# A new instruction order on VectorE, GpSimd and the DMA queue in a token tower, and one subtraction moved from GpSimd to VectorE

## The chip, the cores and the metric

The kernel runs on one core of a Trainium2 chip. The metric is the device time of one execution in microseconds (us), the median of several runs. The core has five engines that run their own instruction streams and meet only at semaphores: TensorE (PE, matrix products), VectorE (DVE, elementwise), ScalarE (ACT, activations), GpSimd (POOL, here indirect DMAs and small elementwise work) and SyncE (SP, which here issues DMAs).

## The reference, cut to what matters

8192 tokens (32 sequences of 256) with 128 possible ids pass through an embedding, a gated convolution mixer and a feed-forward layer of width 512:

```
h  = rms_norm(proj(rms_norm(emb[ids]) ))                       # per token, 512 wide
x  = layernorm(h)
xi, gate = split(x @ w_in.T)                                    # 1024 wide each
xc = causal depthwise conv of 4 taps over xi, + conv_b
h  = h + (silu(xc) * D * silu(gate)) @ w_out.T                  # "mix", 1024 -> 512
a  = gelu(round(layernorm(h) @ W1.T / 0.1) * 0.1)               # "up", 512 -> 2048
h  = h + a @ W2.T                                               # "down", 2048 -> 512
```

Everything ahead of the convolution depends on the token's id alone, so the kernel makes tables of 128 rows (one for each of the four taps with its weight and bias, one for the gate, one for h) and fetches rows by id.

## The kernel before

After the tables and the weights are made (some 150 us), the tokens pass in 16 blocks of 512 (`NB` = 16), each of four tiles of 128 tokens (`TT` = 4, index t). TensorE works in float16, and each float32 operand is kept as a high part and a low part (value minus high part). Of the three products high x high, high x low and low x high, "up" and "down" leave out the one with the weights' low part, because those weights have none (a flag in `low_flag` decides it).

Block n means the block whose mixer output is normed, m = n+1 the block whose convolution is being made, b = n-1 the block whose "down" is being finished. For each tile the work is:

- Convolution of (m, t): GpSimd fetches four rows of 1024 numbers with indirect DMAs (`gather_z` into `zbuf[t%2]`, `gather_taps` into three `tapbuf`) and the gate (`gather_gate` into the single `gbuf`). VectorE adds the taps (`add_taps`, L593, three instructions), ScalarE takes a tanh (L458), VectorE does `silu` (L598) and `gate` (L604), ScalarE writes the float16 high part (`h_hi`, L462), and GpSimd subtracts to get the low part (`h_lo`, L335). SP turns both parts with two DMA transposes into `h_t` (`turn_h`, L234).
- Norm of (n, t): `layer_stats` on VectorE (L610 adds the residual row `resid` to the mixer's result, L613 and L615 mean and variance; L610 also releases the PSUM bank), `layer_rstd` on GpSimd (two instructions on one column, L339 and L341), `layer_norm` on VectorE (L621), `xn_hi` on ScalarE (L468), `xn_lo` on VectorE (L626), and two DMA transposes into `xn_t` (`turn_xn`, L241).
- "Up" of n: 128 matmuls (L786). ScalarE quantises and takes the gelu twice for each of eight pairs p (L472, L477, L481), VectorE subtracts (`act_lo`, L631).
- `finish` of (b, t) on VectorE (L637) reads the "down" result from PSUM, adds h, and writes `out_sb[t%2]`, which SP stores (`store`, L245).

TensorE's order in a block is fixed: mix(n, 0..3) with 96 matmuls (L771), down(b, 0..3) with 128 (L800), up(n) with 128 (L786). mix(n, t) waits for `h_turned[t]` and, from t = 2, for L610 of tile t-2. down(b, t) has two PSUM banks, so down(b, 2) waits for finish(b, 0) and down(b, 3) for finish(b, 1). up(n) waits for all four `xn_turned`.

Every engine's order is written out by hand. VectorE does `conv_and_norm` for block n while TensorE does mix and the first half of down, and `activations` during up. A wait of an instruction holds all that is behind it on its engine. What holds what around the change:

- `h_lo(m, t)` waits for `h_hi(m, t)`, which waits for `gate(m, t)`. Before, it stands in GpSimd's queue right behind `gather_gate`, so ahead of `gather_z` and of the next `layer_rstd`.
- `gather_z` of tile g waits for `h_lo` of tile g-2, which was the last reader of that half of `zbuf`.
- The float16 parts of h lie in the memory of `th`, so tanh of a tile waits for both transposes of the tile two before.
- `xn_hi(n, t)` for t >= 2 waits for both transposes of tile t-2 of `xn`.
- SP issues transposes and stores in one order, and a wait of one holds the others.

## Time and profile before

| | |
|---|---|
| median of 3 runs (1491.91 to 1516.5) | 1509.21 us |
| the profiled execution | 1517.66 us |
| its span, first to last instruction | 1515.8 us |
| busy: PE / DVE / ACT / POOL | 1295.7 / 862.6 / 593.1 / 668.4 us |
| mean granted TensorE clock | 0.928 |

The profiled execution's own time is 1.9 us more than its span and 8.5 us more than the median. Busy times are sums of instructions; a busy TensorE is not a TensorE at its peak, since matmuls overlap and their ends are modelled. The clock is the share of full speed (2.4 GHz) that was granted to TensorE, 0.5 is 1.2 GHz.

### The profile page before, as it was taken

What the parts mean: (1) busy time and instruction counts of PE and PEld (TensorE: products, weight loads), DVE (VectorE), ACT (ScalarE), POOL (GpSimd) and SP (SyncE); (2) the same over time, 40 slices, a digit from 0 to 9 for tenths busy, and PEclk for the clock granted to TensorE, in tenths of its full rate; (3) what the DMA queues carried; (4) which work ended last, traced back from release to release, by engine and by line L of the source; (5) the groups of instructions that cost most, each with busy time, mean ns of one, the idle gap of its engine ahead of it and who ended that gap; (6) DMA issues with size and microseconds to landing.
All of it is one profiled execution on the core that took longest, in us unless ns stands there. A gap on an engine that the chain in (4) does not pass through costs nothing.

```text
span 1515.8 us, 15583 instructions
## 1 busy us (share of the span) xinstructions
PE 1295.7 (85%) x5682; PEld 571.4 (38%) x5682; DVE 862.6 (57%) x862; ACT 593.1 (39%) x615; POOL 668.4 (44%) x592
## 2 busy tenths in 40 slices
PE   6132688799989898989979898989979898989999
PEld 2011233344434343434434343434434343434444
DVE  2675575475656657484656657484646657372411
ACT  1351441524425162624425162624325162624332
POOL 1673556164453717264454627273454627160100
PEclk8566879999999999999999999999999999999999
DMA  8999879677593939588584949486584929582100
GB/s 319 376 302 140 197 223 230 137 181 216 138 253 100 249 115 253 154 199 217 135 239 112 232 139 244 145 202 213 139 235 112 287 83 250 139 185 64 35 21 28
DMA packets 269131, 274.38 MB, mean 181 GB/s; under 512 B 212403, under 2 KB 212531, under 8 KB 267062
## 3 DMA queue, kind: packets, MB, share of 16 engines
q0 software_dynamic: 51200, 184.57, 39.8%
q1 hardware_dynamic: 217910, 89.57, 29.3%
q14 instruction: 13, 0.11, 0.0%
q8 instruction: 8, 0.13, 0.0%
HBM read 204.08 MB, written 19.67 MB: 148 GB/s over the span
## 4 chain that ended last, share of the span: by engine, by line
PE 49%; POOL 20%; DVE 10%; issue 7%; DMA 6%; ACT 4%; DVEq 3%; SPq 1%; ACTq 0%
PE pf L786 28%; PE py L800 18%; POOL th L335 6%; DVE zbuf L593 4%; POOL zbuf L295 4%; POOL tapbuf L295 3%; POOL rstd L341 3%; POOL gbuf L295 3%; DMA xn_t<-act 3%; DVEq L612 2%; PE pm L771 2%; DVE zbuf L604 2%; DVE zbuf L598 2%; DMA tapbuf<-tap_rows,ids 1%; ACT act L481 1%
## 5 line engine op out<-in xcount | busy, mean ns | idle before, releaser
L800 PE MATMUL py<-w2t,a_t 128*128 128x512 f16 x2048 | 480.0, 398 | 90.4 <-DVE out_sb L637 90.4
L786 PE MATMUL pf<-xn_t,w1t 128*128 128x512 f16 x2048 | 452.9, 384 | 39.5 <-DMA xn_t<-act 28.6
L771 PE MATMUL pm<-wot,h_t 128*128 128x512 f16 x1536 | 344.7, 387 | 73.1 <-DMA h_t<-th 66.0
L295 POOL DMA_INDIRECT tapbuf<-tap_rows,ids x192 | 235.7, 1228 | 276.2 <-DVE zbuf L593 227.8
L800 PEld LDWEIGHTS py<-w2t,a_t 128*128 128x128 f16 x2048 | 207.2, 102 | 360.6 <-DVE out_sb L637 97.3
L786 PEld LDWEIGHTS pf<-xn_t,w1t 128*128 128x128 f16 x2048 | 201.9, 99 | 287.8 <-issue 39.6
L631 DVE TENSOR_TENSOR a_t<-act,a_t 128x1024 f16<-128x1024 f32 x128 | 156.7, 1224 | 265.9 <-ACT act L481 265.9
L593 DVE TENSOR_TENSOR zbuf<-zbuf,tapbuf 128x1024 f32<-128x1024 f32 x192 | 250.9, 1307 | 79.1 <-DMA tapbuf<-tap_rows,ids 73.0
L771 PEld LDWEIGHTS pm<-wot,h_t 128*128 128x128 f16 x1536 | 151.3, 99 | 264.4 <-issue 47.5
L295 POOL DMA_INDIRECT gbuf<-gate_rows,ids x64 | 69.7, 1089 | 323.0 <-DVE zbuf L604 313.9
L472 ACT ACTIVATE a_t<-pf 128x1024 int16<-128x1024 f32 x128 | 131.0, 1023 | 184.3 <-PE pf L786 184.3
L468 ACT ACTIVATE act<-act 128x512 f16<-128x512 f32 x64 | 40.3, 629 | 327.8 <-DVE act L621 315.2
L458 ACT ACTIVATE th<-zbuf 128x1024 f32<-128x1024 f32 x64 | 67.2, 1050 | 222.7 <-DVE zbuf L593 222.7
L335 POOL TENSOR_TENSOR th<-zbuf,th 128x1024 f16<-128x1024 f32 x64 | 138.2, 2159 | 12.2 <-ACT th L462 10.6
L477 ACT ACTIVATE a_t<-a_t 128x1024 f16<-128x1024 int16 x128 | 135.3, 1057 | 4.1
L481 ACT ACTIVATE act<-a_t 128x1024 f32<-128x1024 int16 x128 | 133.1, 1040 | 0.0
L637 DVE SCALAR_TENSOR_TENSOR out_sb<-py,h 128x512 f32<-128x512 f32 x64 | 43.9, 686 | 143.1 <-DMA out_dram<-out_sb 74.2
L462 ACT ACTIVATE th<-zbuf 128x1024 f16<-128x1024 f32 x64 | 67.6, 1057 | 120.3 <-DVE zbuf L604 120.3
L626 DVE SCALAR_TENSOR_TENSOR act<-act 128x512 f16<-128x512 f32 x64 | 94.3, 1473 | 15.2 <-ACT act L468 15.2
L598 DVE SCALAR_TENSOR_TENSOR zbuf<-th,zbuf 128x1024 f32<-128x1024 f32 x64 | 94.5, 1476 | 13.1 <-ACT th L458 13.1
L295 POOL DMA_INDIRECT zbuf<-tap_rows,ids x64 | 84.0, 1313 | 39.0 <-DMA tap_rows<-zbuf 19.1
L604 DVE TENSOR_TENSOR zbuf<-gbuf,zbuf 128x1024 f32<-128x1024 f32 x64 | 78.2, 1222 | 3.6
(62 smaller groups left out, 383.2 us busy)
## 6 DMA issues: line engine op xcount, KB each, us to landing
out_dram<-out_sb SPq DMA_DIRECT2D x64, 256.0 KB, 6.2
a_t<-in_L_ffn_W_dram SPq DMA_DIRECT2D x8, 1024.0 KB, 10.6
w2t<-in_L_attn_w_in_dram SPq DMA_DIRECT2D x4, 1024.0 KB, 15.0
tapbuf<-tap_rows,ids POOLq DMA_INDIRECT x192, 6.9
h<-in_L_attn_conv_w_dram SPq DMA_DIRECT2D x1, 2048.0 KB, 15.7
a_t<-in_L_attn_w_out_dram SPq DMA_DIRECT2D x2, 1024.0 KB, 23.4
h_t<-th SPq DMA_TRANSPOSE x128, 5.3
xn_t<-act SPq DMA_TRANSPOSE x128, 6.2
```

The costliest lines, as they stand in the source:

```text
L295: nc.gpsimd.indirect_dma_start(out=dst, out_offset=None, in_=table, in_offset=bass.IndirectOffsetOnAxis(ap=ids[:, lag, g:g + 1], axis=0)). ...
L335: nc.gpsimd.tensor_tensor(hh[:, t % 2, 1, :], zbuf[:, t % 2, :], hh[:, t % 2, 0, :], ALU.subtract).then_inc(h_lo_done, 1)
L472: nc.scalar.activation(quant(p), pf[p % 2][:, :, :], ACT.Copy, scale=QUANT / (S_XN * S_W)).then_inc(quant_done, 1)
L477: nc.scalar.activation(a_t[:, 0, 2 * p:2 * p + 2, :], quant(p), ACT.Gelu_apprx_tanh, scale=1.0 / QUANT).then_inc(gelu_done, 1)
L481: nc.scalar.activation(act32[:, p % 2, :, :], quant(p), ACT.Gelu_apprx_tanh, scale=1.0 / QUANT).then_inc(gelu_done, 1)
L593: nc.vector.tensor_tensor(zt, zt, tapbuf[:, j - 1, :], ALU.add).then_inc(tap_added, 1)
L598: nc.vector.scalar_tensor_tensor(zt, th[:, t % 2, :], 1.0, zt, ALU.add, ALU.mult).then_inc(u_done, 1)
L604: nc.vector.tensor_tensor(zt, gbuf[:, :], zt, ALU.mult).then_inc(h_done, 1)
L631: nc.vector.tensor_tensor(a_t[:, 1, 2 * p:2 * p + 2, :], act32[:, p % 2, :, :], a_t[:, 0, 2 * p:2 * p + 2, :], ALU.subtract).then_inc(a_lo ...
L771: mm = nc.tensor.matmul(pm[t % 2][:, :], h_t[:, s, k, t * P:(t + 1) * P], wot[:, w, k, :], start=(k == 0 and s == w), stop=(k == KI - 1 an ...
L786: mm = nc.tensor.matmul(pf[p % 2][:, j, :], w1t[:, w, k, cols], xn_t[:, s, k, :], start=(k == 0 and w == s), stop=(k == KD - 1 and (w, s) ...
L800: mm = nc.tensor.matmul(py[t % 2][:, :], a_t[:, s, k, tile], w2t[:, w, k, :], start=(k == 0 and s == w), stop=(k == KF - 1 and (s, w) == p ...
```

## The change

`h_lo` is taken out of GpSimd's stream and put into VectorE's, as the same subtraction on the same operands. GpSimd keeps its fetches and `layer_rstd`. In the steady loop its order is now gate(m,1), rstd 0, z(m,2), rstd 1, gate(m,2), z(m,3), rstd 2, taps(m,3), rstd 3, gate(m,3), z(m+1,0), taps(m+1,0), gate(m+1,0), z(m+1,1), taps(m+1,1), then the four residual rows (before: ahead of taps(m+1,0)), taps(m+1,2).

VectorE's steady order is new too: stats of a tile come one place earlier, finish(b,0) stands ahead of xn_lo(n,3) and of add_taps(m,3), finish(b,1) ahead of silu(m,3), and each h_lo stands at the place that the diff shows. SP turns h tiles 2 and 3 of the next block behind the first two stores, where before tiles 0 to 2 stood among the transposes of xn and tile 3 behind the first store. `layer_norm` from tile 2 on waits for `xn_lo` of tile t-2 instead of `xn_hi`; both stand ahead of it on VectorE or are done by then.

```diff
             for n in range(1, NB):
                 for t in range(TT):
-                    if n + 1 < NB and t < TT - 1:
+                    if n + 1 < NB and t < 2:
                         turn_h(n + 1, t)
                     turn_xn(n, t)
                 for t in range(TT):
                     store(n - 1, t)
-                    if n + 1 < NB and t == 0:
-                        turn_h(n + 1, TT - 1)
+                    if n + 1 < NB and t < 2:
+                        turn_h(n + 1, t + 2)
...
-            def h_lo(m, t):
-                pool.wait_ge(h_hi_done, TT * m + t + 1)
-                nc.gpsimd.tensor_tensor(hh[:, t % 2, 1, :], zbuf[:, t % 2, :], hh[:, t % 2, 0, :], ALU.subtract).then_inc(h_lo_done, 1)
...
                 if conv:
                     gather_gate(m, 1)
-                    h_lo(m, 0)
+                layer_rstd(n, 0)
+                if conv:
                     gather_z(m, 2)
-                layer_rstd(n, 0)
+                layer_rstd(n, 1)
                 if conv:
                     gather_gate(m, 2)
-                    h_lo(m, 1)
                     gather_z(m, 3)
-                layer_rstd(n, 1)
+                layer_rstd(n, 2)
                 if conv:
                     gather_taps(m, 3)
-                layer_rstd(n, 2)
+                layer_rstd(n, 3)
                 if conv:
                     gather_gate(m, 3)
-                    h_lo(m, 2)
                 if more:
                     gather_z(m + 1, 0)
-                layer_rstd(n, 3)
+                    gather_taps(m + 1, 0)
+                    gather_gate(m + 1, 0)
+                if more:
+                    gather_z(m + 1, 1)
+                    gather_taps(m + 1, 1)
                 if conv:
                     for t in range(TT):
                         gather_residual(m, t)
                 if more:
-                    gather_taps(m + 1, 0)
-                    gather_gate(m + 1, 0)
-                if conv:
-                    h_lo(m, 3)
-                if more:
-                    gather_z(m + 1, 1)
-                    gather_taps(m + 1, 1)
                     gather_taps(m + 1, 2)
...
+            def h_lo(m, t):
+                dve.wait_ge(h_hi_done, TT * m + t + 1)
+                nc.vector.tensor_tensor(hh[:, t % 2, 1, :], zbuf[:, t % 2, :], hh[:, t % 2, 0, :], ALU.subtract).then_inc(h_lo_done, 1)
...
                 layer_stats(n, slot_n, 0)
                 if conv:
                     silu(m, 1)
+                    h_lo(m, 0)
+                layer_stats(n, slot_n, 1)
                 layer_norm(n, slot_n, 0)
                 if conv:
                     gate(m, 1)
-                layer_stats(n, slot_n, 1)
+                layer_stats(n, slot_n, 2)
+                layer_norm(n, slot_n, 1)
                 xn_lo(n, 0)
                 if conv:
+                    h_lo(m, 1)
                     add_taps(m, 2)
-                layer_norm(n, slot_n, 1)
-                layer_stats(n, slot_n, 2)
+                layer_stats(n, slot_n, 3)
+                layer_norm(n, slot_n, 2)
                 xn_lo(n, 1)
                 if conv:
                     silu(m, 2)
-                layer_norm(n, slot_n, 2)
-                if conv:
                     gate(m, 2)
-                layer_stats(n, slot_n, 3)
+                layer_norm(n, slot_n, 3)
                 xn_lo(n, 2)
-                layer_norm(n, slot_n, 3)
+                if conv:
+                    h_lo(m, 2)
+                finish(b, slot_b, 0)
                 xn_lo(n, 3)
                 if conv:
                     add_taps(m, 3)
-                finish(b, slot_b, 0)
+                finish(b, slot_b, 1)
                 if conv:
                     silu(m, 3)
                     gate(m, 3)
-                finish(b, slot_b, 1)
                 if more:
                     add_taps(m + 1, 0)
+                if conv:
+                    h_lo(m, 3)
                 finish(b, slot_b, 2)
                 finish(b, slot_b, 3)
```

In the first two blocks, which are written out outside the loop, `h_lo` goes to VectorE as well: behind the weights' second part for block 0, behind the last `xn_lo` for (1, 0), and ahead of `add_taps` in the odd steps of the first up phase for (1, 1) to (1, 3).

## Rows read from the trace of the kernel before

**Rows 1.** Timeline of TensorE: start us, us, instruction, tile, count, idle before.

```profile
360.36 27.79 PE L786 MATMUL pf<-xn_t,w1t 128*128 128x512 f16 x128
...
896.42 20.89 PE L771 MATMUL pm<-wot,h_t 128*128 128x512 f16 x96
917.15 13.98 PE L800 MATMUL py<-w2t,a_t 128*128 128x512 f16 x64
937.21 16.78 PE L800 MATMUL py<-w2t,a_t 128*128 128x512 f16 x64 [6.08 <-DVE out_sb L637]
953.82 27.79 PE L786 MATMUL pf<-xn_t,w1t 128*128 128x512 f16 x128
...
1381.19 27.79 PE L786 MATMUL pf<-xn_t,w1t 128*128 128x512 f16 x128
...
1457.17 27.79 PE L786 MATMUL pf<-xn_t,w1t 128*128 128x512 f16 x128
```

**Rows 2.** Waits from 360 to 1382 us: engine, releaser, us, times, longest.

```profile
PE py L800 <- DVE out_sb L637: 77.8, 12, 7.9
```

**Rows 3.** Stretches of one block: PE, PEld, DVE, ACT, POOL busy, clock, DMA share.

```profile
937.20:940.00 2.80, 2.79 (x7) 1.02 (x8) 2.22 (x2) 0.44 (x1) 2.20 (x2) 0.50 1.11 154
940.00:943.00 3.00, 3.00 (x8) 1.03 (x7) 0.83 (x2) 1.06 (x1) 2.66 (x3) 0.52 1.00 234
```

**Rows 4.** Timeline of VectorE in the same block.

```profile
899.72 1.23 DVE L631 TENSOR_TENSOR a_t<-act,a_t 128x1024 f16<-128x1024 f32 x1 [2.23 <-ACT act L481]
...
905.48 2.39 DVE L598 SCALAR_TENSOR_TENSOR zbuf<-th,zbuf 128x1024 f32<-128x1024 f32 x1 [0.41 <-ACT th L458]
...
912.88 2.45 DVE L626 SCALAR_TENSOR_TENSOR act<-act 128x512 f16<-128x512 f32 x1
...
921.01 0.66 DVE L626 SCALAR_TENSOR_TENSOR act<-act 128x512 f16<-128x512 f32 x1
...
932.82 3.73 DVE L593 TENSOR_TENSOR zbuf<-zbuf,tapbuf 128x1024 f32<-128x1024 f32 x3
936.47 0.68 DVE L637 SCALAR_TENSOR_TENSOR out_sb<-py,h 128x512 f32<-128x512 f32 x1
```

**Rows 5.** Timeline of GpSimd in the same block.

```profile
904.64 2.14 POOL L335 TENSOR_TENSOR th<-zbuf,th 128x1024 f16<-128x1024 f32 x1
...
909.01 0.58 POOL L341 TENSOR_TENSOR rstd<-veps,minus_half 128x1 f32<-128x1 f32 x1
...
916.59 1.56 POOL L341 TENSOR_TENSOR rstd<-veps,minus_half 128x1 f32<-128x1 f32 x1
```

**Rows 6.** Groups by line and form, 868 to 953 us: count, busy us, mean ns.

```profile
L593 DVE TENSOR_TENSOR zbuf<-zbuf,tapbuf 128x1024 f32<-128x1024 f32 x12 | 14.7, 1223 | 5.6 <-DMA tapbuf<-tap_rows,ids 5.3
...
L613 DVE BATCH_NORM_STATS2 bn<-h 128x6 f32 x4 | 2.8, 694 | 0.4
...
L610 DVE SCALAR_TENSOR_TENSOR h<-pm,resid 128x512 f32 x4 | 2.7, 682 | 0.0
...
L621 DVE TENSOR_SCALAR act<-h,mv,rstd 128x512 f32 x4 | 2.2, 544 | 4.2 <-POOL rstd L341 4.2
```

**Rows 7.** DMA issues from 903 to 955 us: count, median us to landing.

```profile
tapbuf<-tap_rows,ids POOLq DMA_INDIRECT x9, 7.7
h_t<-th SPq DMA_TRANSPOSE x8, 5.0
xn_t<-act SPq DMA_TRANSPOSE x8, 7.5
```

**Rows 8.** Timeline of TensorE, first block of the loop and the up before.

```profile
153.95 15.88 PE L786 MATMUL pf<-xn_t,w1t 128*128 128x512 f16 x64 [20.22 <-DMA xn_t<-act]
...
274.36 29.22 PE L786 MATMUL pf<-xn_t,w1t 128*128 128x512 f16 x128 [8.38 <-DMA xn_t<-act]
```

**Rows 9.** Timeline of VectorE in the first up.

```profile
167.33 5.61 DVE L593 TENSOR_TENSOR zbuf<-zbuf,tapbuf 128x1024 f32<-128x1024 f32 x3
```

**Rows 10.** Timeline of SyncE's transposes, first block of the loop.

```profile
246.19 13.86 SPq L241 DMA_TRANSPOSE xn_t<-act  x4
```

More of the change, by code:

```diff
@@ L351, in _ @@
                 gather_gate(0, t)
-                h_lo(0, t - 1)
                 if t + 1 < TT:
@@ L356, in _ @@
             gather_taps(1, 0)
-            h_lo(0, TT - 1)
             gather_z(1, 1)
@@ L365, in _ @@
             gather_gate(1, 1)
-            h_lo(1, 0)
             gather_z(1, 2)
@@ L374, in _ @@
                 gather_gate(g // TT, g % TT)
-                h_lo(1, t)
                 gather_z((g + 1) // TT, (g + 1) % TT)
@@ L385, in _ @@
                     gather_gate(m, 1)
-                    h_lo(m, 0)
-                    gather_z(m, 2)
                 layer_rstd(n, 0)
                 if conv:
-                    gather_gate(m, 2)
-                    h_lo(m, 1)
-                    gather_z(m, 3)
+                    gather_z(m, 2)
                 layer_rstd(n, 1)
                 if conv:
-                    gather_taps(m, 3)
+                    gather_gate(m, 2)
+                    gather_z(m, 3)
                 layer_rstd(n, 2)
                 if conv:
+                    gather_taps(m, 3)
+                layer_rstd(n, 3)
+                if conv:
                     gather_gate(m, 3)
-                    h_lo(m, 2)
                 if more:
                     gather_z(m + 1, 0)
-                layer_rstd(n, 3)
+                    gather_taps(m + 1, 0)
[3 more added lines that the diff above has]
+                    gather_taps(m + 1, 1)
                 if conv:
@@ L619, in layer_norm @@
                 if t >= 2:
-                    dve.wait_ge(xn_hi_done, TT * n + t - 1)
+                    dve.wait_ge(xn_lo_done, TT * n + t - 1)
                 nc.vector.tensor_scalar(xn[:, t % 2:t % 2 + 1, :], h1[:, bass.ds(slot + t, 1), :], mv[:, t, 0:1], rstd[:, t:t + 1],
@@ L649, in _ @@
                 part_lo(WOUT_QUADS + 2 * t + 1)
+                h_lo(0, t)
             layer_stats(0, 0, 0)
@@ L668, in _ @@
             xn_lo(0, 3)
+            h_lo(1, 0)
             add_taps(1, 1)
@@ L673, in _ @@
                 if p % 2 == 1:
+                    if g < 2 * TT:
+                        h_lo(g // TT, g % TT)
                     add_taps((g + 1) // TT, (g + 1) % TT)
@@ L698, in conv_and_norm @@
                     silu(m, 2)
-                layer_norm(n, slot_n, 2)
+                    gate(m, 2)
+                layer_norm(n, slot_n, 3)
+                xn_lo(n, 2)
                 if conv:
-                    gate(m, 2)
-                layer_stats(n, slot_n, 3)
-                xn_lo(n, 2)
-                layer_norm(n, slot_n, 3)
+                    h_lo(m, 2)
+                finish(b, slot_b, 0)
                 xn_lo(n, 3)
```

## The prediction, made before the changed kernel ran

> **What bounds the kernel now.** I began with TensorE's timeline, because the busy shares of the table hide where it idles. From the start of one up to the start of the next, the last block takes 75.98 us (1381.19 to 1457.17): 352 matmuls without a wait. The twelve blocks before it take 1020.83 us together (360.36 to 1381.19), 85.07 each [rows 1]. So each loses 9.1 us. In the block at 896.42 the loss is in one place: the second half of down starts at 937.21 after 6.08 us of idling for VectorE's L637, and then its 64 matmuls take 16.78 us where the first 64 took 13.98 [rows 1]. The list of waits says that this wait is 77.8 us in the twelve blocks, 6.5 each [rows 2]. The windows explain the rest: behind the idle time the granted clock is 0.50 and 0.52 of full speed, the lower of the two levels, for the next 5.8 us [rows 3]. Mix, the first half of down and up follow each other without a gap [rows 1].
>
> So TensorE sets the pace but for one wait: down(b,2) needs finish(b,0), which VectorE reaches at 936.47, directly behind add_taps(m,3) [rows 4]. TensorE wanted it at 930.97 (917.15 plus twice 6.91). VectorE's way from the end of act_lo (900.95) to finish(b,0) is what has to be read next: 35.5 us.
>
> **Why that way is long.** The work in it, at undisturbed durations: three silu and three gates (I price every 1024-wide instruction by L593's 1.22 [rows 6]) make 7.4; two add_taps of 3.7 [rows 4] make 7.4; four stats of 0.68 + 0.69 + 0.18 and two drains, about 1.75, make 7.0 [rows 6]; four norms of 0.54 less their overlap make 1.9 [rows 6]; four xn_lo of 0.66 make 2.7 [rows 4]. Sum 26.4. The other 9.1 us are disturbance. A silu beginning at 905.48 takes 2.39 us and ends 1.1 us after GpSimd's h_lo (904.64 to 906.78) [rows 5]; an xn_lo beginning at 912.88 takes 2.45 us instead of 0.66 while the next tile's h_lo runs [rows 4]. VectorE thus does nothing while h_lo runs. The third h_lo does it again, so 1.2 + 1.8 + 1.8 = 4.8 us. The remaining 4.3 us are mostly waits of norm for GpSimd's rstd, 4.2 us in the four tiles [rows 6], since rstd stands behind h_lo (2.14 us [rows 5]) and a gather. On this the Trainium skill ("SBUF — State Buffer", section "Who interferes with whom") says that a VectorE instruction with two SBUF inputs contends with a GpSimd instruction that reads SBUF; the two rows agree.
>
> **The change, part by part.** My origin is now the start of mix; in the block shown that is 896.42. TensorE would like finish(b,0) by 20.73 (mix) + 2 x 6.91 = 34.6, finish(b,1) by 41.5, and xn turned by 20.73 + 27.63 = 48.4.
>
> *h_lo leaves GpSimd.* The 4.8 us of blocking go, and rstd and the gathers move 2.14 us forward each time. A gain that nothing in the trace opposes.
>
> *h_lo comes to VectorE.* No row of before shows it there; the nearest is L631, the same operation on the same shapes and types (float16 from two SBUF inputs, 128x1024), 1.23 us [rows 4]. Three lie ahead of finish(b,0): +3.7 us. Bounds: 0.66 (if it ran like half the width) and 2.4 (held throughout by something on GpSimd, as in [rows 4]); I take 1.23, since the large GpSimd reader is gone. What is left there and reads is rstd, 0.58 us alone and 1.56 us once, at 916.59, while VectorE was in add_taps [rows 5]. By the same section of the skill this is the price of the move, as the new two-input instruction can hold rstd. I put at most 1.0 us on each of four rstd.
>
> *finish(b,0) ahead of xn_lo(n,3) and add_taps(m,3).* -3.7 - 0.7 = -4.4 us [rows 4].
>
> *Waits in the new order*, by walking the queues from the origin. act_lo ends at 4.5; silu(0), gate(0), stats(0) to 8.7; ScalarE writes h_hi(0) and tanh(1) until 9.0; silu(1), h_lo(0), stats(1), norm(0), gate(1) to 14.8. The third mix tile ends at 3 x 5.18 = 15.5, so stats(2) waits 0.7; stats(2), norm(1), xn_lo(0), h_lo(1) to 19.7; add_taps(2) to 23.3; stats(3), norm(2), xn_lo(1), silu(2), gate(2) to 28.5. rstd(3) on GpSimd stands behind gather_taps(m,3), whose three fetches can start with the first tap added (20.8) and end near 27; with one blocking it is ready at 29.2. norm(3), xn_lo(2), h_lo(2) to 31.5; finish(b,0) to 32.1. That is 2.5 us ahead of the 34.6. The wait of 6.5 us should vanish, and the low clock behind it (2.6 us a block) with it.
>
> *finish(b,1).* It stands behind xn_lo(n,3), which waits for xn_hi(n,3) and so for the transposes of xn(n,1). Their low part goes out at 26.1; with 7.5 us to landing [rows 7] it is there at 33.7, ScalarE is done at 34.4, xn_lo(3) at 35.1, add_taps(m,3) at 38.8, finish(b,1) at 39.4. Slack 2.1 us. This is the new place where a DMA holds VectorE; queued behind it are add_taps(m,3), the second bank and all gathers of the next taps.
>
> *SP.* Transposes of h tiles 2 and 3 move behind those of xn, so xn(n,3) goes out at 35.1 to 37 and lands by about 43.5, 4.9 us before up needs it. h(m,2) goes at 38 and h(m,3) at about 50 + 5.0 [rows 7], while mix(m,3) begins more than 40 us later: nothing.
>
> *h_lo(m,3) and the residual rows later.* Taps (m+1,0) are fetched as add_taps(m,3) goes, 36 to 40, and with 7.7 us [rows 7] are added by about 49; h_lo(m,3) then costs 1.23 while VectorE would only wait for the first act_lo at 55. z and taps of (m+1,1) are issued from 50 to 54, landed by 62; add_taps(m+1,1), due at 59.7, holds the third act_lo by about 2 us, and two pairs of buffers (3.45 us each) cover that. The residual rows are there near 67, needed at 83. All free while those covers hold.
>
> *The start.* In the first up, add_taps took 5.61 us against 3.73 because h_lo ran beside it [rows 9, 4]; now h_lo (1.23) comes first, -0.7 us three times, and the last xn_lo ahead of up, which has an h_lo in front of it too, is no longer held, -1.8 by the same excess as at 912.88 [rows 4]: 4 us together. In the first loop block, up starts at 274.36 after waiting 8.38 us for transposes [rows 8], whose four issues alone take 13.86 us [rows 10]. There VectorE starts late, so earlier instructions carry through until the transposes bind. The new order saves its wait for finish (6.5) and about 2 of the transposes' time. First loop block and start: -12 us, bounds -2 and -25.
>
> **Sum.** Ahead of the twelve blocks stands one of 86.0 us (274.36 to 360.36 [rows 8, 1]). The thirteen take 86.0 + 1020.8 = 1106.8 us, where 13 x 75.98 = 987.7 would do: 119.1 us of loss. If all of it went, 1517.7 - 119.1 - 12 = 1386.6 us. With margins of 2 to 5 us under a DMA system that is full in this stretch (share 1.0 and above [rows 3]), I leave 0.6 us a block, 8 us: 1395 us. The forecast is made against the profiled execution. The median of before is 8.5 us lower, which I don't subtract: it must stem from blocks that lost less, and those lose nothing in either case now.
>
> **Rivals.**
> 1. *VectorE's way shortens, but not enough.* rstd is held each time (4 x 1.0 us) and xn_lo(3) waits for slower transposes (9.4 instead of 7.5 is seldom, but gathers are now denser). Beyond 2.1 to 2.5 us of slack it shows on down. With 3 us of wait left and half of the low clock (1.3), 13 x 4.3 = 56 us come back: 1443 us. For it: the walk has a slack of only 2 us over 30. Against: a third of the time it counts on is measured blocking that surely goes.
> 2. *The transposes of xn take the place of finish.* The first loop block shows it: 8.38 us [rows 8]. If DMAs denser by 85/76 cost 5 us of slack and 4 more, up waits 4 us a block: 1395 + 52 = 1447 us.
> 3. *Slower.* The chain add_taps(m+1,0), h_lo(m,3), gather_z(m+1,1), taps (m+1,1) is in series now, and add_taps(m+1,1) stands ahead of the third act_lo. If those fetches land at 62 no harm is done; each us beyond about 65 stops the gelus and then up. It decides against the change from 9.1 us on, a landing near 74, 24 us after the issue where 7.7 is the rule. At 12 us a block: 1517.7 - 12 + 13 x 2.9 = 1543 us.
> 4. *No effect*: finish(b,0) still waits as long, as its wait has another cause (the store's buffer). Against it: in the block shown it starts directly behind add_taps [rows 4]. 1510 us.
>
> **How the numbers follow.** Forecast 0.70 (own range 1380 to 1415), rival 1 0.13, rival 2 0.08, rival 3 0.04, rival 4 0.05. The range of 8 in 10 reaches from 1380, just under the sum with nothing left over, into rivals 1 and 2: 1435. About 2% (30 us) is what a measurement of this kernel can tell from no change: faster than 1479 are the forecast and the first two rivals, 0.91; within it rival 4 and the mild end of others, 0.05; slower 0.04.
>
> **What the profile after would show.** PE's L800 no longer waits for L637; up to up is 76 to 77 us; the granted clock is 1.00 through the loop; no silu or xn_lo of 2.4 us; L335's 64 instructions appear on DVE with about 1.23 us, and DVE's busy time stays near 860 us (+79 for h_lo, less the blocking). finish(b,0) ends 31 to 34 us after mix starts. It would be wrong if xn_lo(n,3) or norm(n,3) started more than 2.5 us later than in the walk, or if up waited for xn_t.

## The result and the profile after

The changed kernel takes 1376.05 us in the median of four runs (1367.69 to 1385.43), the kernel before 1503.61 us beside it. The ratio is 0.918, with a 95% interval of 0.908 to 0.928: 8% faster. The profiled execution took 1385.43 us, its span is 1383.6 us. The ratios here and below are of mean times, without executions that took over 1.5% longer than the fastest of their kernel.

The timeline of TensorE after (columns as in rows 1):

```profile
157.39 16.35 PE L787 MATMUL pf<-xn_t,w1t 128*128 128x512 f16 x64 [15.29 <-DMA xn_t<-act]
...
259.44 7.07 PE L787 MATMUL pf<-xn_t,w1t 128*128 128x512 f16 x32
268.20 20.89 PE L787 MATMUL pf<-xn_t,w1t 128*128 128x512 f16 x96 [1.69 <-ACT a_t L459]
...
337.28 27.79 PE L787 MATMUL pf<-xn_t,w1t 128*128 128x512 f16 x128
...
896.72 20.88 PE L772 MATMUL pm<-wot,h_t 128*128 128x512 f16 x96
917.44 27.79 PE L801 MATMUL py<-w2t,a_t 128*128 128x512 f16 x128
...
1324.93 27.79 PE L787 MATMUL pf<-xn_t,w1t 128*128 128x512 f16 x128
```

From 337.28 to 1324.93 there are thirteen blocks in 987.65 us, 75.97 each: what 352 matmuls take without a wait. In [rows 1] it was 85.07. The 128 matmuls of down are one stretch of 27.79 us now, with no idling for `finish` and no slow second half. What TensorE still loses in the loop is 1.69 us in its first block, where it waits for ScalarE's quantising of the first pair of "up". On ScalarE that stands behind tanh(m+1,0), which here waits for the transposes of h(m,2):

```profile
266.18 1.06 ACT L445 ACTIVATE th<-zbuf 128x1024 f32<-128x1024 f32 x1 [13.63 <-DMA h_t<-th]
```

The groups of the page (out<-in xcount | busy, mean ns | idle before it):

```profile
L801 PE MATMUL py<-w2t,a_t 128*128 128x512 f16 x2048 | 444.6, 379 | 0.0
...
L585 DVE SCALAR_TENSOR_TENSOR zbuf<-th,zbuf 128x1024 f32<-128x1024 f32 x64 | 78.4, 1226 | 13.0 <-ACT th L445 13.0
...
L595 DVE TENSOR_TENSOR th<-zbuf,th 128x1024 f16<-128x1024 f32 x64 | 77.9, 1218 | 1.1 <-ACT th L449 1.1
```

Down has no idle time ahead of it. silu (L585) takes 1226 ns in the mean, against 1476 in the page of before. h_lo (L595) takes 1218 ns on VectorE, against 1224 for L631 in the page of before. VectorE in the block that begins at 896.72:

```profile
905.77 1.23 DVE L585 SCALAR_TENSOR_TENSOR zbuf<-th,zbuf 128x1024 f32<-128x1024 f32 x1 [0.41 <-ACT th L445]
906.91 1.22 DVE L595 TENSOR_TENSOR th<-zbuf,th 128x1024 f16<-128x1024 f32 x1
...
928.33 0.68 DVE L629 SCALAR_TENSOR_TENSOR out_sb<-py,h 128x512 f32<-128x512 f32 x1
929.01 0.69 DVE L618 SCALAR_TENSOR_TENSOR act<-act 128x512 f16<-128x512 f32 x1
929.62 3.74 DVE L580 TENSOR_TENSOR zbuf<-zbuf,tapbuf 128x1024 f32<-128x1024 f32 x3
933.27 0.68 DVE L629 SCALAR_TENSOR_TENSOR out_sb<-py,h 128x512 f32<-128x512 f32 x1
```

finish(b,0) is L629 at 928.33. It ends 32.3 us after the start of mix; the walk had 32.1, TensorE wanted it at 34.6. finish(b,1) ends at 933.95, 37.2 us after, where the walk had 39.4. GpSimd in the same block:

```profile
905.71 0.57 POOL L337 TENSOR_TENSOR rstd<-veps,minus_half 128x1 f32<-128x1 f32 x1
...
910.34 1.44 POOL L337 TENSOR_TENSOR rstd<-veps,minus_half 128x1 f32<-128x1 f32 x1
...
919.02 1.56 POOL L337 TENSOR_TENSOR rstd<-veps,minus_half 128x1 f32<-128x1 f32 x1
```

rstd takes 0.57 us at 905.71, where VectorE is idle when it starts, and 1.44 and 1.56 us beside gate (910.13) and add_taps (916.41), which have two inputs in SBUF.

### The profile page after: what moved, and what is told of

It is laid out like the page before. It is cut to its first block, busy times and chain, and to the rows that moved or that the text cites. A ratio compares the mean times of both kernels' runs of the same rounds, so it can differ in the third digit from the quotient of the medians.

```text
span 1383.6 us, 15583 instructions
## 1 busy us (share of the span) xinstructions
PE 1259.1 (91%) x5682; PEld 565.4 (41%) x5682; DVE 851.6 (62%) x926; ACT 592.3 (43%) x615; POOL 541.4 (39%) x528
## 4 chain that ended last, share of the span: by engine, by line
PE 83%; DMA 7%; DVE 5%; ACT 2%; issue 1%; POOL 1%; SPq 1%; DVEq 1%; ACTq 0%; POOLq 0%
PE py L801 30%; PE pf L787 30%; PE pm L772 22%; DMA h_t<-th 3%; DMA tapbuf<-tap_rows,ids 3%; DVE zbuf L580 1%; PE pm L752 1%; DMA xn_t<-act 1%; DMA h_t<-n_L_tok_proj_weight_dram 1%; DVE zbuf L591 1%; DVE a_t L623 1%; DVE zbuf L585 1%; PE py L758 0%; POOL tapbuf L295 0%; DVEq L603 0%
## 5 line engine op out<-in xcount | busy, mean ns | idle before, releaser
L801 PE MATMUL py<-w2t,a_t 128*128 128x512 f16 x2048 | 444.6, 379 | 0.0
L623 DVE TENSOR_TENSOR a_t<-act,a_t 128x1024 f16<-128x1024 f32 x128 | 156.2, 1224 | 254.3 <-ACT act L468 254.3
L801 PEld LDWEIGHTS py<-w2t,a_t 128*128 128x128 f16 x2048 | 200.4, 98 | 241.6
L580 DVE TENSOR_TENSOR zbuf<-zbuf,tapbuf 128x1024 f32<-128x1024 f32 x192 | 235.0, 1224 | 97.1 <-DMA tapbuf<-tap_rows,ids 92.3
L295 POOL DMA_INDIRECT zbuf<-tap_rows,ids x64 | 76.2, 1191 | 250.7 <-DVE th L595 232.8
L585 DVE SCALAR_TENSOR_TENSOR zbuf<-th,zbuf 128x1024 f32<-128x1024 f32 x64 | 78.4, 1226 | 13.0 <-ACT th L445 13.0
L591 DVE TENSOR_TENSOR zbuf<-gbuf,zbuf 128x1024 f32<-128x1024 f32 x64 | 78.3, 1224 | 5.3 <-DMA gbuf<-gate_rows,ids 0.2
L595 DVE TENSOR_TENSOR th<-zbuf,th 128x1024 f16<-128x1024 f32 x64 | 77.9, 1218 | 1.1 <-ACT th L449 1.1
L295 POOL DMA_INDIRECT resid<-tok_rows,ids x64 | 70.7, 1104 | 19.5 <-issue 19.5
L629 DVE SCALAR_TENSOR_TENSOR out_sb<-py,h 128x512 f32<-128x512 f32 x64 | 43.2, 684 | 54.4 <-PE py L801 48.9
## 6 DMA issues: line engine op xcount, KB each, us to landing
w2t<-in_L_attn_w_in_dram SPq DMA_DIRECT2D x4, 1024.0 KB, 14.9
```

The lines of the kernel that those rows point to most:

```text
L295: nc.gpsimd.indirect_dma_start(out=dst, out_offset=None, in_=table, in_offset=bass.IndirectOffsetOnAxis(ap=ids[:, lag, g:g + 1], axis=0)). ...
L580: nc.vector.tensor_tensor(zt, zt, tapbuf[:, j - 1, :], ALU.add).then_inc(tap_added, 1)
L585: nc.vector.scalar_tensor_tensor(zt, th[:, t % 2, :], 1.0, zt, ALU.add, ALU.mult).then_inc(u_done, 1)
L591: nc.vector.tensor_tensor(zt, gbuf[:, :], zt, ALU.mult).then_inc(h_done, 1)
L595: nc.vector.tensor_tensor(hh[:, t % 2, 1, :], zbuf[:, t % 2, :], hh[:, t % 2, 0, :], ALU.subtract).then_inc(h_lo_done, 1)
L623: nc.vector.tensor_tensor(a_t[:, 1, 2 * p:2 * p + 2, :], act32[:, p % 2, :, :], a_t[:, 0, 2 * p:2 * p + 2, :], ALU.subtract).then_inc(a_lo ...
```

## The experiments

All are compared with the kernel before on the same chip. Because executions differ in the start (below), I also give for each profile the time from the second up (n = 1) to the end of the span, which the loop fills together with the last down, and the end of finish(b,0) in one block near 900 us, counted from the start of mix. Without a wait the first would be 14 x 75.98 + 58.6 = 1122.3 us; TensorE wants the second at 34.6.

| kernel | ratio to before (95%) | second up to the end | finish(b,0) |
|---|---|---|---|
| before | 1 | 1241.4 | 40.7 |
| changed | 0.918 (0.908 to 0.928) | 1124.2 | 32.3 |
| order only | 0.919 (0.911 to 0.928) | 1124.6 | 30.3 |
| move only | 1.019 (1.009 to 1.029) | 1269.8 | 40.9 |
| move, GpSimd's order | 1.007 (1.002 to 1.012) | 1252.3 | 42.2 |
| finish early | 0.945 (0.937 to 0.952) | 1159.5 | 35.8 |
| finish early, SyncE's order | 0.990 (0.979 to 1.001) | 1224.4 | 35.7 |
| changed, SyncE's old order | 0.956 (0.945 to 0.967) | 1181.5 | 32.3 |
| changed, GpSimd subtractions | 0.979 (0.971 to 0.987) | 1223.7 | 36.5 |
| changed, one more on VectorE | 0.915 (0.906 to 0.923) | 1133.9 | 33.5 |
| changed, three more | 0.933 (two executions) | 1159.1 | 35.8 |
| changed, tanh later in the first up | 0.917 (0.911 to 0.923) | 1128.1 | |

### The move alone

```diff
 # VectorE, the old order, with each h_lo put in
                     silu(m, 1)
+                    h_lo(m, 0)
                 layer_norm(n, slot_n, 0)
...
+                    h_lo(m, 1)
                     add_taps(m, 2)
...
                 xn_lo(n, 2)
+                    h_lo(m, 2)
                 layer_norm(n, slot_n, 3)
...
                     add_taps(m + 1, 0)
+                    h_lo(m, 3)
                 finish(b, slot_b, 2)
 # GpSimd: the same order as before, its h_lo taken out
```

> The old order, with h_lo taken from GpSimd to VectorE. Theory (blocking and order share the gain): the 4.8 us of blocking and most of the 4.2 us of waits for rstd leave VectorE's way to finish(b,0), 3.7 us of h_lo come in: 35.5 becomes some 31, finish(b,0) ends near 35.9 us after the start of mix where 34.6 is wanted. TensorE waits 1 to 2 us a block instead of 6.5: a ratio to before of 0.93 to 0.95 (about 1410 to 1425 us in the profiled execution). Rival A (the order does it all): the wait stays over 5 us, ratio over 0.98. Rival B (the move does it all): ratio 0.92, as with the whole change.

It is 1 to 3% slower than before, so no gain at all: my theory that blocking and order share the gain fell, and what it expected of rival A (a wait over 5 us, a ratio over 0.98) is what came. VectorE and GpSimd in the block from 910.95:

```profile
921.14 1.22 DVE L595 TENSOR_TENSOR th<-zbuf,th 128x1024 f16<-128x1024 f32 x1
924.48 0.55 DVE L612 TENSOR_SCALAR act<-h,mv,rstd 128x512 f32 x1 [2.12 <-POOL rstd L337]
...
951.15 0.68 DVE L628 SCALAR_TENSOR_TENSOR out_sb<-py,h 128x512 f32<-128x512 f32 x1
```

```profile
918.20 0.94 POOL L295 DMA_INDIRECT gbuf<-gate_rows,ids  x1 [17.75 <-DVE zbuf L591]
922.63 0.94 POOL L295 DMA_INDIRECT zbuf<-tap_rows,ids  x1 [3.49 <-DVE th L595]
...
923.87 0.57 POOL L337 TENSOR_TENSOR rstd<-veps,minus_half 128x1 f32<-128x1 f32 x1
```

The blocking is gone, silu and xn_lo have their plain durations. But rstd (923.87) stands behind the fetch of z, which waits 3.49 us for the h_lo that VectorE ends at 922.36, so norm waits 2.12 us for it. The fourth rstd stands in the same way, and costs 2.12 us too. With 3.7 us of h_lo added, finish(b,0) ends as late as before (40.9 and 40.7 us). In the loop TensorE waits 80.0 us for finish (before: 83.9), and up waits 22.0 us in six waits for xn_t behind the second up, where the profile of before has none; the loop is 28 us longer. What makes those transposes late was not separated.

### The order alone

```diff
 # the changed kernel, h_lo back on GpSimd (blocks 0 and 1 as before)
                 layer_rstd(n, 0)
                 if conv:
+                    h_lo(m, 0)
                     gather_z(m, 2)
...
                     gather_gate(m, 2)
+                    h_lo(m, 1)
                     gather_z(m, 3)
...
                     gather_gate(m, 3)
+                    h_lo(m, 2)
...
                     gather_gate(m + 1, 0)
+                if conv:
+                    h_lo(m, 3)
```

> The new order, with h_lo left on GpSimd, each right ahead of the fetch of z that waits for it. Theory: without 4.4 us of add_taps and xn_lo ahead of finish(b,0), but with the blocking (4.8 us) and some 2 us of waits for rstd: finish(b,0) ends near 36 us, TensorE waits 1.5 us or more a block: ratio 0.93 to 0.96. Rival B (the move does it all): ratio over 0.97. Rival A (the order does it all): 0.92.

This is rival A: the new order of VectorE, GpSimd and SyncE does all that the time shows (1124.6 us from the second up on, against 1124.2). finish(b,0) ends 2 us earlier than in the changed kernel, because h_lo is not on VectorE's way. And it blocks less than I had counted:

```profile
903.25 1.22 DVE L598 SCALAR_TENSOR_TENSOR zbuf<-th,zbuf 128x1024 f32<-128x1024 f32 x1 [0.41 <-ACT th L458]
...
923.82 0.68 DVE L638 SCALAR_TENSOR_TENSOR out_sb<-py,h 128x512 f32<-128x512 f32 x1
931.11 0.69 DVE L627 SCALAR_TENSOR_TENSOR act<-act 128x512 f16<-128x512 f32 x1 [6.62 <-ACT act L468]
...
935.37 0.68 DVE L638 SCALAR_TENSOR_TENSOR out_sb<-py,h 128x512 f32<-128x512 f32 x1
```

```profile
903.74 2.72 POOL L335 TENSOR_TENSOR th<-zbuf,th 128x1024 f16<-128x1024 f32 x1
...
910.12 2.14 POOL L335 TENSOR_TENSOR th<-zbuf,th 128x1024 f16<-128x1024 f32 x1
...
923.87 2.14 POOL L335 TENSOR_TENSOR th<-zbuf,th 128x1024 f16<-128x1024 f32 x1
```

silu begins at 903.25, h_lo at 903.74: now silu keeps its 1.22 us and h_lo takes 2.72. Whichever starts first is not held. The second h_lo (910.12) begins as VectorE's wait for mix ends, and stats and norm, which have at most one input in SBUF, run beside it (0.69, 0.69, 0.18 and 0.82 us, only the norm longer than elsewhere); the next xn_lo begins at 912.47, after its end. The third (923.87) lies beside finish, which has one SBUF input, and a wait. So the prediction's "VectorE thus does nothing while h_lo runs" was too broad. In the kernel before, too, L615 runs at 904.88 in its plain 0.18 us, beside the h_lo of 904.64; silu and xn_lo, which were held, have two SBUF inputs.

What the order alone does not have in this block is slack further on: xn_lo(n,3) at 931.11 waited 6.62 us (for xn_hi, which waits for the transposes of xn(n,1)), so finish(b,1) ended at 936.05, 41.9 us after the start of mix, and TensorE waited 0.30 us, its only wait for finish in the loop. In the changed kernel it is 37.2. So in these two blocks the changed kernel has 4.7 us more slack at finish(b,1), and the move gives no time that could be measured.

### finish early, and nothing else

```diff
                 layer_norm(n, slot_n, 3)
+                finish(b, slot_b, 0)
                 xn_lo(n, 3)
                 if conv:
                     add_taps(m, 3)
-                finish(b, slot_b, 0)
+                finish(b, slot_b, 1)
                 if conv:
                     silu(m, 3)
                     gate(m, 3)
-                finish(b, slot_b, 1)
```

> The kernel before, with nothing changed but finish(b,0) ahead of xn_lo(n,3) and add_taps(m,3), and finish(b,1) ahead of silu(m,3). Theory: 4.4 of the 6.5 us a block go, the wait left is 1.7 to 2 us and after so short a wait the clock may stay up: between 4.4 and 7 of 9.1 us a block come back, 13 blocks: 57 to 91 us, ratio 0.94 to 0.96. Rival (the wait of finish is for its output buffer or another cause): no change, ratio over 0.99.

The ratio is as forecast; two moved lines are worth 5.5%. TensorE:

```profile
699.62 15.67 PE L800 MATMUL py<-w2t,a_t 128*128 128x512 f16 x64 [2.58 <-DVE out_sb L637]
...
805.09 30.03 PE L786 MATMUL pf<-xn_t,w1t 128*128 128x512 f16 x128 [12.62 <-DMA xn_t<-act]
...
947.99 13.99 PE L800 MATMUL py<-w2t,a_t 128*128 128x512 f16 x64 [1.03 <-DVE out_sb L637]
...
1026.72 13.99 PE L800 MATMUL py<-w2t,a_t 128*128 128x512 f16 x64 [2.59 <-DVE out_sb L637]
```

Mostly it waits 1.03 us (forecast 1.7 to 2), and its next 64 matmuls take 13.99 us: no lower clock. At 699.62 it has waited 2.58 us and the matmuls take 15.67; at 1026.72 it has waited 2.59 and they take 13.99. At 805.09 up waits 12.62 us for the transposes of xn, once.

### GpSimd's order added to the move

```diff
 # move only, and GpSimd in the loop as in the changed kernel:
                     gather_gate(m, 1)
-                    gather_z(m, 2)
                 layer_rstd(n, 0)
+                    gather_z(m, 2)
...
```

> The run with the old order and h_lo on VectorE, and in addition GpSimd's new order in the loop (rstd ahead of the fetch of z that waits for h_lo). Theory formed from the first four runs: on VectorE alone the move lost because rstd stood behind fetches that wait for h_lo; of its four waits for rstd (5.4 us in the block at 911 us) some 4 go. finish(b,0) ends near 36.5 us after the start of mix, not 40.9: TensorE waits about 2 us a block, and at so short a wait the clock stays up. Ratio to before 0.95 to 0.97. Rival (GpSimd's order is worth nothing, VectorE's own order does it): ratio 1.00 to 1.02 as without it.

The theory's mechanism was there, its result not: the time is that of before. Norm's waits for rstd shrink to 0.46 and 0.70 us, but:

```profile
940.53 2.48 DVE L580 TENSOR_TENSOR zbuf<-zbuf,tapbuf 128x1024 f32<-128x1024 f32 x2
947.82 1.23 DVE L580 TENSOR_TENSOR zbuf<-zbuf,tapbuf 128x1024 f32<-128x1024 f32 x1 [4.81 <-DMA tapbuf<-tap_rows,ids]
948.96 0.68 DVE L628 SCALAR_TENSOR_TENSOR out_sb<-py,h 128x512 f32<-128x512 f32 x1
```

add_taps(m,3) waits 4.81 us for its third tap (taps landed after 12.0 us in the median of that stretch, against 7.7 in [rows 7]), and in the old order finish(b,0) is behind it. The place of `finish` decides: a wait for a DMA stands ahead of it in one order and behind it in the other.

### SyncE's order

```diff
 # the changed kernel with
-                    if n + 1 < NB and t < 2:
+                    if n + 1 < NB and t < TT - 1:
                         turn_h(n + 1, t)
                     turn_xn(n, t)
...
-                    if n + 1 < NB and t < 2:
-                        turn_h(n + 1, t + 2)
+                    if n + 1 < NB and t == 0:
+                        turn_h(n + 1, TT - 1)
```

> The changed kernel with the old order of the transposes on SyncE (h tile 2 between xn tiles 1 and 2, h tile 3 behind the first store). Theory: h_lo(m,2) ends at 31.7 us and then holds the transposes of xn tiles 2 and 3; they land by 45 to 47 us, ahead of the 48.4 where up wants them: no change, ratio to before 0.915 to 0.925, with at most single waits of up for xn_t. Rival (SyncE's order is a part that the gain needs): up waits 2 to 4 us a block for xn_t, ratio 0.94 to 0.95.

The rival holds, with a ratio a little above its 0.94 to 0.95. VectorE and finish(b,0) are where they are in the changed kernel, and up waits for xn_t 61.8 us in all, 46.5 of them in twelve blocks of the loop. In the block from 942.70:

```profile
972.48 3.34 SPq L234 DMA_TRANSPOSE h_t<-th  x2
975.87 14.90 SPq L241 DMA_TRANSPOSE xn_t<-act  x4
```

```profile
995.24 29.47 PE L787 MATMUL pf<-xn_t,w1t 128*128 128x512 f16 x128 [4.04 <-DMA xn_t<-act]
```

The transposes of h(m,2) go out at 972.48, ahead of those of xn tiles 2 and 3. I had priced that at the issue, 3 us. But the four of xn then take 14.90 us to issue and land after 13.7 us in the median, against 6.0 for the six of the changed kernel in the like stretch (DMA issues from 973 to 992 us, then of the changed kernel from 919 to 932; count, median us to landing):

```profile
xn_t<-act SPq DMA_TRANSPOSE x4, 13.7
```

```profile
xn_t<-act SPq DMA_TRANSPOSE x6, 6.0
```

The DMA share is 1.0 and above there in both. So 512 KB of transposes ahead of them cost xn far more than their issue. That it is the place in a full system is the reading that fits; no run varied the load.

### finish early with SyncE's order

```diff
 # finish early, and SyncE's loop as in the changed kernel
```

> The kernel before with two parts of the new order only: finish(b,0) and finish(b,1) early on VectorE, and SyncE's new order. GpSimd, h_lo and the rest of VectorE's order stay. Theory: finish alone left 1.03 us of wait a block for finish (14 us in all) and single waits of up for xn_t; with SyncE's order the latter go: ratio to before 0.925 to 0.940. Rival A (SyncE's order matters only where VectorE is fast enough): 0.945, as with finish alone. Rival B (these two parts are the whole gain): 0.918.

None of the three: with the old GpSimd order the new SyncE order costs most of what finish early had won. TensorE waits 68.9 us in up for ScalarE (14 times), 58.4 of them in the loop. In the block from 947.49:

```profile
1002.82 1.23 DVE L593 TENSOR_TENSOR zbuf<-zbuf,tapbuf 128x1024 f32<-128x1024 f32 x1 [0.34 <-DMA tapbuf<-tap_rows,ids]
```

```profile
1004.08 1.06 ACT L458 ACTIVATE th<-zbuf 128x1024 f32<-128x1024 f32 x1 [11.72 <-DVE zbuf L593]
```

```profile
1006.11 22.58 PE L786 MATMUL pf<-xn_t,w1t 128*128 128x512 f16 x96 [2.01 <-ACT a_t L472]
```

add_taps(m+1,0) waits 4.89, 3.88 and 0.34 us for its three taps and ends at 1004.05, 56.6 us after the start of mix, where the changed kernel has 46.0 and finish early alone 51.9 in the block shown of it. ScalarE's tanh(m+1,0) starts then, and the quantising of up's first pair, which stands right behind it, at 1005.05. After 32 matmuls up needs that pair's bank and waits. Eleven of the twelve waits in the loop are of this kind, and one comes from act_lo.

The path is not the one of my third rival (add_taps(m+1,1) ahead of the third act_lo). It is one place earlier: add_taps(m+1,0), tanh(m+1,0), the first quantising, the third pair of up. Why the taps come late here, the kernels don't separate: the residual rows go ahead of them, as in finish early, and the transposes of h(m,2) and h(m,3) now go out at the same time.

### More work on GpSimd

```diff
 # the changed kernel
+            def shadow():
+                pool.drain()
+                nc.gpsimd.tensor_tensor(scratch, (128x896 of w2t as float32), (128x896 of w1t), ALU.subtract)
...
                     gather_gate(m, 1)      # and (m, 2), (m, 3)
+                    shadow()
```

> The changed kernel, with three extra GpSimd subtractions a block (two SBUF inputs, 896 wide, about 1.9 us each) right behind gather_gate(m,1), (m,2) and (m,3), on constants and into a scratch tile, so that nobody waits for their result. Theory (the two engines exclude each other): VectorE's two-input instructions that meet one are held by 1 to 1.8 us, rstd and the z fetches come 1.9 us later; finish(b,0) ends 3 to 6 us later than the 32.3 us of the changed kernel, against a slack of 2.2 us: TensorE waits 1 to 4 us a block, 13 to 50 us in all, ratio to before 0.93 to 0.95. Rival (only the data dependence of h_lo on GpSimd cost time): VectorE's instructions keep their durations and the time stays at the changed kernel's, ratio 0.918.

Only partly an answer, and dearer than forecast (0.979, where 0.93 to 0.95 was expected). The drain that had to stand ahead of it waited 3.7 to 5.4 us behind a fetch in the block shown, so GpSimd lost more than 1.9 us each time:

```profile
902.59 1.89 POOL L336 TENSOR_TENSOR scratch<-w2t,w1t 128x896 f16<-128x896 f32 x1 [4.64 <-issue]
...
912.67 2.37 POOL L336 TENSOR_TENSOR scratch<-w2t,w1t 128x896 f16<-128x896 f32 x1 [3.72 <-issue]
```

```profile
910.83 5.30 DVE L589 TENSOR_TENSOR zbuf<-zbuf,tapbuf 128x1024 f32<-128x1024 f32 x3
```

add_taps at 910.83 takes 5.30 us, not 3.73, beside a GpSimd instruction for whose result nobody waits: blocking exists without a dependence, and GpSimd's instruction is stretched as well (2.37 for 1.89). finish(b,0) came 4.2 us later, TensorE waited 2.1 us a block for it, and 2 to 6 us more in up, each time behind a late add_taps(m+1,0) and its tanh (in the block shown add_taps(m+1,0) ends at 951.15, tanh starts at 951.19, and up goes on at 953.21).

### More work on VectorE

```diff
 # the changed kernel, ahead of h_lo(m, 2), once or three times
+                    dve.drain()
+                    nc.vector.tensor_tensor(scratch, (128x896 of w2t as float32), (128x896 of w1t), ALU.subtract)
```

> The changed kernel with one more VectorE subtraction (896 wide, on constants, 1.1 us plus a drain of about 0.1) ahead of h_lo(m,2) and finish(b,0). Theory: the profile after has finish(b,0) end 2.2 us before TensorE wants the bank, finish(b,1) 4.3 us before: the 1.2 us are inside both: ratio 0.918 as without it. Rival (the way of VectorE still sets the pace somewhere): +1.2 us a block, 17 us, ratio 0.929.

> The same with three such subtractions (3.6 us). Theory: 1.4 us a block are beyond the slack of 2.2 us; TensorE waits about 1.4 us in each of 14 blocks and keeps its full clock, as it did after the 1.03 us waits of the run with finish early: +20 us, ratio about 0.931. Rival (a short wait drops the clock too): +2.6 us a block more, ratio 0.95 or higher.

With one, TensorE never waits for finish. With three it waits 17.0 us in 14 waits, 1.2 each (forecast 1.4), and its clock stays up behind them:

```profile
PE pf L792 <- ACT a_t L460: 24.0, 12, 5.2
...
PE py L806 <- DVE out_sb L630: 17.0, 14, 1.7
```

```profile
936.54 13.99 PE L806 MATMUL py<-w2t,a_t 128*128 128x512 f16 x64 [1.16 <-DVE out_sb L630]
...
960.61 22.58 PE L792 MATMUL pf<-xn_t,w1t 128*128 128x512 f16 x96 [3.17 <-ACT a_t L460]
```

```profile
958.58 1.06 ACT L446 ACTIVATE th<-zbuf 128x1024 f32<-128x1024 f32 x1 [13.05 <-DMA h_t<-th]
```

So the slack of 2.2 us is real. But each also brings waits of up for ScalarE (L460), 24.0 us with three, 19.3 with one (9 to 10 of each lie in the first up). All of those in the loop, ten and eight, come after 32 matmuls of up, behind tanh(m+1,0). That tanh was held by add_taps(m+1,0) in twelve of them and by the transposes of h(m,2) in six, as at 958.58. So this second path has less slack than finish has. With three, the loop of the profiled execution lost 35 us, not the 20 that were forecast: 17.0 us are the waits for finish, 14.2 these waits, and 3.4 the slower matmuls behind two of them. The ratio of 0.933, against 0.931 forecast, hides this; the median of all four executions is 1412.07 us, 0.942 of that of before. With one, the loop of the profiled execution lost 10 us, which the ratio doesn't show (it took 1393.84 us, the median is 1377.13).

### The first up

```diff
 # the changed kernel, ScalarE, block 0
-                if p % 2 == 1 and p < NP - 1:
-                    g = TT + 1 + p // 2
+                g = TT + 1 + p // 2
+                if p % 2 == 1 and p < NP - 1:
                     h_hi(g // TT, g % TT)
-                    tanh((g + 1) // TT, (g + 1) % TT)
+                if p % 2 == 0 and p > 0:
+                    tanh(g // TT, g % TT)
```

> The changed kernel with one move on ScalarE in the first up phase: tanh of the next tile stands behind the quantising and gelu of the following pair instead of ahead of them. Theory: TensorE's two waits of 4.7 us there and half of the slow going shrink; up(0) takes some 36 us instead of 43.5, 3 to 7 us of it stay until the end: ratio to before 0.913 to 0.916. Rival: VectorE's and the taps' chain of 14 us a pair of steps sets this phase, the wait comes back as a longer wait of mix(1,2) for L601: ratio 0.918.

The first up takes 36.8 us, as forecast (36), where the changed kernel has 43.5. From the first up to the second it is 94.05 us against 102.05 and 100.5 in two profiles of the changed kernel, so 6 to 8 us are won there. But the loop of this execution has seven short waits of up behind tanh(m+1,0) and is 4 us longer, and the ratio can't be told from that of the changed kernel.

### Both kernels once more

> The changed kernel once more, for its trace. Theory: the blocks from the second of the loop on take 75.97 us each as before; what differs between executions lies ahead of the second up (at 259.44 us in the profile after), by up to 10 us either way. Rival: the blocks differ between executions.

> The kernel before once more, for its trace. Theory: the same spread ahead of the first up (153.95 us in the profile before, 141.8 in the run with finish early, whose instructions up to there are the same), while the twelve blocks of the loop take 85 us each, within 1 us. Rival: the spread between executions of before lies in the blocks.

```profile
138.30 15.34 PE L787 MATMUL pf<-xn_t,w1t 128*128 128x512 f16 x64 [15.29 <-DMA xn_t<-act]
...
238.83 27.90 PE L787 MATMUL pf<-xn_t,w1t 128*128 128x512 f16 x128
```

```profile
139.17 16.84 PE L786 MATMUL pf<-xn_t,w1t 128*128 128x512 f16 x64 [20.01 <-DMA xn_t<-act]
```

The same kernel reaches its first up at 157.39 or at 138.30 us, and the rest follows: the spans are 1383.6 and 1363.1, and from the second up to the end it is 1124.2 and 1124.3. For the kernel before it is 153.95 and 139.17, and 1241.4 and 1250.2 from the second up: its loop differs too, by 8.8 us, mostly by one wait of up of 7.90 us for transposes and the slower 128 matmuls behind it (29.68 us). For the changed kernel the expectation held for the blocks (three waits of 0.6 to 1.7 us in 28), but the second up differs by 20.6 us, where up to 10 was forecast. For the kernel before the rival has a share. Over all fourteen profiles the first up lies at 138 to 163 us, with h_lo on either engine, behind waits for the transposes of h in the stage that also loads the weights.

## Why the prediction was right and wrong

*The bound, the direction and the place* were right: one wait, for finish(b,0), and the low clock behind it. The walk gave 32.1 us for its end, measured are 32.3, and that is not luck: the fourth rstd is ready at 29.3 us (walk 29.2) and h_lo(m,2) ends at 31.7 (walk 31.5). The 119.1 us of loss in thirteen blocks are gone but for 1.9, and the clock's 2.6 us a block with them.

*The time was too high by 19 us, and just outside the range.* Three terms carry it. First the reserve, "0.6 us a block, 8 us": 1.9 us measured. A slack of 2.2 us absorbed all that varied in the loop at finish(b,0); the 1.9 us are the wait behind tanh(m+1,0). Second, "first loop block and start: -12 us": 14.9 us in the profiles: 3.4 us later at the first up and 18.4 us less from there to the second, since up(n=1) did not wait for transposes at all. These two are 9 us: with what was measured in their place the sum is 1386, and the profiled execution took 1385.4. Third, and as large, the median. I left out the 8.5 us by which the median of before lies under its profiled execution, on the ground that it "must stem from blocks that lost less", and no row stood behind that. It is the step that failed: subtracted as well, it gives 1377, and the median is 1376. What the runs show in its place: two executions of the changed kernel differ by 20.5 us, of which 19.1 lie ahead of the first up, outside all that the change touches in the loop. Of before, the execution that reaches its first up 14.8 us earlier has a loop that is 8.8 us longer, not one that lost less. So the profiled execution of the changed kernel lies above its median as that of before does, by 9.4 us. That the two offsets are so close is luck, as both profiles happen to have late starts (153.95 and 157.39), and of the other executions in the medians there is no trace.

*h_lo on VectorE*: taken 1.23 us, measured 1.218. *rstd held*: the bound of 1.0 us each was good, 0.9 and 1.0 in two of four, both hidden by the order.

*The 4.8 us of blocking and the waits for rstd* were real in the kernel before, but I took them as the gain of moving h_lo. The runs show otherwise: with the new order and h_lo on GpSimd the ratio is the same, as the order puts h_lo beside VectorE's waits and instructions with one SBUF input, or lets VectorE start first; with the move in the old order it is 1.019. In the prediction the terms of the move (-4.8 and +3.7) nearly cancel, and the waits for rstd that were to go with it come back where the fetch of z stands ahead of rstd and waits for h_lo.

*finish(b,1)* was 2.2 us too late, since the transposes of xn(n,1) were through 5.5 us after xn_lo(n,1) in this block (922.87 to 928.35), where the walk had 7.5. *SyncE's part* got no term. Its cost I put at nothing ("mix(m,3) begins more than 40 us later: nothing") by looking at mix alone; but tanh(m+1,0), ahead of up's first quantising, waits for the transposes of h(m,2) too, and this is the 1.69 us that is left in the loop. Its gain I did not count either. It is needed: without it xn's transposes queue behind h's, and the ratio is 0.956.

*The rivals.* The first two didn't come true in the changed kernel. The second is what the old SyncE order gives (up waits 3.9 us), and of the third only the start is right: add_taps(m+1,0) is the next limit, but by way of tanh(m+1,0) and the first quantising, which neither the walk nor the rival had, and not by add_taps(m+1,1). In the kernels to which work was added it showed as waits of 0.2 to 6.1 us a block, not in every block, far from turning the change into a loss. The fourth, that finish(b,0) waits for something else, is out: with only the two `finish` instructions moved, it ends 4.9 us earlier.

What stays open: why the start takes such different times. And the shares of GpSimd's and VectorE's own order within the new order were not separated beyond `finish`; the runs show that SyncE's order hurts where only `finish` is early, that it is needed in the whole, and that the parts aren't additive.

## What to carry to other kernels

Where one wait of the bounding engine is left, put the instruction that ends it ahead of everything that may wait for a DMA; two lines moved were worth 5.5% here, and in the new order a 1.2 us subtraction three times a block on or off that engine's way less than can be measured (0.918 and 0.919). An order over several queues is one thing: finish early alone gave 0.945, with SyncE's order 0.990, GpSimd's order gave 1.007 with the move in VectorE's old order, and the whole order 0.919. Walk the engine behind the wait as well: what limited the kernels with more work was an instruction of ScalarE that stood ahead of up's quantising. Before a forecast is set against a median, find in the trace where executions differ; if it lies outside the change, the offset can carry over to the changed kernel.

## What the runs showed of the hardware that was not expected

- The length of a wait alone did not tell whether TensorE's granted clock fell. In the loops of the fourteen profiles it stayed at full after every wait of up to 1.8 us (64 matmuls in 13.99 us after 1.03 and 1.16 us) and fell after every one from 3.9 us on. Between them it did either: in one execution it fell after 2.58 us (15.67 us; 0.61 in the 3.3 us behind it) and not after 2.59 (13.99), and after waits of 3.3 us for xn_t it fell in one block (29.47 us for up) and not in the next (27.79).
- VectorE and GpSimd hold each other in both directions, where VectorE's instruction has two inputs in SBUF: silu 2.39 us beside an h_lo that had begun [rows 4, 5], h_lo 2.72 us beside a silu that had begun. "SBUF — State Buffer" of the Trainium skill (section "Who interferes with whom") says that the issue order decides who blocks; the two traces agree. A one-column rstd took 1.44 and 1.56 us beside such an instruction, and 0.57 where VectorE was idle.
- A drain on GpSimd right behind an indirect fetch waited 3.7 to 5.4 us in the block shown (205.9 us for all 42).
- The time to landing of the 128 KB transposes went from 6.0 to 13.7 us when two 256 KB transposes of h stood in the queue right ahead (medians of four and of six), at a DMA share of 1.15 and 1.04.
